# Recurrence without its backward sum, router one tile earlier, unordered shared adds, and products that keep TensorE running

**Profile.** The page is one execution under the profiler, slowest core; times in us unless marked ns, Lnnn a source line. Parts: engine busy times, 40 slices in busy tenths (PEclk is TensorE's granted clock), DMA queues, the critical chain, the costliest instruction groups (busy, mean ns, idle before and its releaser), DMA issues.

```text
span 678.6 us, 12477 instructions
## 1 busy us (share of the span) xinstructions
PE 608.5 (90%) x3728; PEld 378.4 (56%) x3729; DVE 469.1 (69%) x961; ACT 466.3 (69%) x680; POOL 162.2 (24%) x192
## 2 busy tenths in 40 slices
PE   5696989976988999886995999999999999999984
PEld 2342334434645666544653666666666666666653
DVE  1898998799857568776855767768677686733330
ACT  1688964977494564567847778687787877866661
POOL 2060000000022212766233222222222222222222
PEclk9899899988989899998997999999999999999997
DMA  8990005010002811345844443112221221121112
GB/s 287 375 314 0 1 0 206 32 46 17 1 8 55 324 13 21 107 82 145 315 93 118 121 154 85 31 31 31 31 31 32 34 36 31 31 32 16 17 16 23
DMA packets 26448, 56.74 MB, mean 84 GB/s; under 512 B 3344, under 2 KB 22672, under 8 KB 25008
## 3 DMA queue, kind: packets, MB, share of 16 engines
q1 hardware_dynamic: 16896, 44.74, 19.4%
q0 software_dynamic: 9520, 11.61, 11.1%
HBM read 37.44 MB, written 18.89 MB: 83 GB/s over the span
## 4 chain that ended last, share of the span: by engine, by line
PE 60%; DVE 15%; ACT 8%; issue 7%; POOL 5%; DMA 5%; POOLq 0%; SPq 0%; DVEq 0%; ACTq 0%
PE ps L1421 28%; PE ps L1444 14%; PE ps L1455 5%; POOL moved_rows L572 4%; PE ps L1344 4%; PE ps L1318 2%; PE ps L1379 2%; DMA out_rows<-yb,idx 2%; DVE weight_slots L944 2%; ACT h_T L734 1%; DVE work L1187 1%; DVE weight_slots L1043 1%; DVE weight_slots L940 1%; PE ps L1412 1%; DVE h_T L1210 1%
## 5 line engine op out<-in xcount | busy, mean ns | idle before, releaser
L1421 PE MATMUL ps<-weight_slots,xT 128*128 (+1 forms) x1320 | 279.6, 368 | 4.6 <-ACT weight_slots L681 3.0
L1421 PEld LDWEIGHTS ps<-weight_slots,xT 128*128 128x128 f16 x1320 | 130.0, 99 | 135.1 <-issue 8.7
L552 POOL DMA_INDIRECT out_rows<-yb,idx x55 | 87.3, 1586 | 355.6 <-ACT yb L730 288.4
L1444 PE MATMUL ps<-weight_slots,h_T 128*128 (+1 forms) x1155 | 140.0, 278 | 18.7 <-DVE h_T L1213 18.7
L1444 PEld LDWEIGHTS ps<-weight_slots,h_T 128*128 128x128 f16 x1155 | 112.1, 99 | 35.6 <-issue 14.9
L1187 DVE TENSOR_TENSOR work<-work,ps 128x938 f32<-128x938 f32 x55 | 62.2, 1131 | 61.9 <-PE ps L1421 52.7
L1210 DVE TENSOR_TENSOR h_T<-ps,h_T 128x896 f16<-128x896 f32 x55 | 59.9, 1089 | 54.9 <-ACT h_T L734 54.7
L725 ACT ACTIVATE work<-work 128x938 f32<-128x938 f32 x55 | 54.1, 984 | 53.8 <-DVE work L1187 53.8
L673 ACT ACTIVATE weight_slots<-weight_slots,wscale (+1 forms) x64 | 56.8, 893 | 21.0 <-DVE wscale L904 16.3
L666 ACT ACTIVATE xT<-ps 128x512 f16<-128x512 f16 x55 | 32.8, 596 | 52.8 <-PE ps L1412 52.7
L720 ACT ACTIVATE work<-ps,gup_inv 128x938 f32<-128x938 f32 x55 | 57.0, 1037 | 10.3 <-PE ps L1421 10.2
(11 more groups left out here) (202 smaller groups left out, 654.0 us busy)
## 6 DMA issues: line engine op xcount, KB each, us to landing
weight_slots<-in_experts SPq DMA_DIRECT2D x9, 2900.0 KB, 10.7
moved_rows<-weight_slots SPq DMA_DIRECT2D x1, 5070.0 KB, 29.1
xin<-moved_rows SPq DMA_DIRECT2D x39, 130.0 KB, 2.1
weight_slots<-in_x_t SPq DMA_DIRECT2D x4, 512.0 KB, 7.3
out_rows<-work SPq DMA_DIRECT2D x16, 128.0 KB, 1.8
weight_slots<-in_w_in_t SPq DMA_DIRECT2D x1, 1024.0 KB, 10.3
weight_slots<-in_w_out SPq DMA_DIRECT2D x1, 1024.0 KB, 10.9
out_rows<-yb,idx POOLq DMA_INDIRECT x55, 3.8
```

Of the source, the lines that this page charges most:

```text
L552: G.indirect_dma_start(out, bass.IndirectOffsetOnAxis(ap=idx[:, u:u + 1], axis=0), yb[:, u, :], None, compute_op=ALU.add).then_inc(added, 16)
L1421: ins = M(bank(2 * which + b, 0, HALF), xT[:, part, c, :], Wh[:, bass.ds(at + (a + low * I + b * HALF), HALF)], start=(c == 0 and part == ...
L1444: M(bank(6, 0, D), h_T[:, part, c, :], Wh[:, bass.ds(at + (a + low * DU), D)], start=(c == 0 and part == 0 and low == 0), stop=False)
```

**Starting point.**

- time, median of 3 runs: 679.11 us (678.61 to 681.8)
- the profiled execution: own time, span: 680.38 us, 678.6 us
- busy: TensorE, VectorE, ScalarE, GpSimd: 608.5, 469.1, 466.3, 162.2 us
- chain that ended last: TensorE, VectorE, ScalarE, GpSimd, DMA: 60%, 15%, 8%, 5%, 5%
- TensorE products of an expert tile (L1421, L1444, L1455): 279.6 + 140.0 + 57.0 us over 55 tiles, 8.7 us each
- first shared tile's product starts, first routed tile is turned: 159.66 us, 319.66 us

**Reference program.**

```python
# layer 0
xs = (x * ys) @ cond_weight * d                  # per batch
x1 = x + quant(gelu(quant(xs) @ Wq_in + b_in)) @ Wq_out + b_out
# layer 1, recurrence over the sequence
f, i = sigmoid(x1 @ Wf + bf), sigmoid(x1 @ Wi + bi)
log_ret = log(f / (f + i + EPS) + EPS)
C = cumsum(log_ret, axis=1)
scaling[s] = exp(C[last] - C[s - 1])             # C[-1] = 0
hid = cumsum(scaling * i / (f + i + EPS) * (x1 @ Wh + bh)) + exp(C) * cond
# layer 1, experts: 938 hidden features each
out = x1 + swiglu(hid, shared)
p, sel = top_k(softmax(hid @ gate_w.T), 2)
out += sum over the 2 chosen e of p_e / (p_0 + p_1 + 1e-8) * swiglu(hid, expert[e])
```

**Change tried.** Six parts. (1) 22 products whose result is not used stand ahead of layer 0's first product, and an activation on a tile that is no longer needed calls Gelu early. (2) The backward scan of the recurrence is gone: the forward sum and its last value, given to the exponential as a per-partition bias, stand in for it; ScalarE's calls in the recurrence are reordered, and so are TensorE's last recurrence step and the turning of the first rows, with 12 more unused products. (3) The second batch's terms are split in two functions around the tile's other VectorE work. (4) `weigh` and `place` run one tile earlier, the sends with them, and the last four rows' preparation later. (5) The shared tiles' adds take their row numbers directly and no longer wait for each other. (6) The scaling of experts 0 and 1 is spread over tiles 12 to 17.

```diff
-MAXIMA = {10: ((0, 0, 1), (0, 0, 0), (0, 1, 1)), 11: ((0, 1, 0), (1, 0, 1), (1, 1, 1)), 12: ((1, 0, 0), (1, 1, 0))}
-OWN = {11: 0, 12: 1}
+MAXIMA = {10: (((0, 0, 1),), ((0, 1, 1),), ((0, 0, 0), (0, 1, 0))), 11: (((1, 0, 1),), ((1, 1, 1),), ((1, 0, 0),)),
+          12: ((), (), ((1, 1, 0),))}
+OWN = {11: 0, 13: 1}
-SENDS = {9: range(0, T), 10: range(T, TOPK * T)}
+SENDS = {8: range(0, T), 9: range(T, TOPK * T)}
-ROWS = {2: 4, 5: 8, 7: 12}
+ROWS = {2: 4, 5: 8, 9: 12}
-LOGITS, CHOOSE, WEIGH, PLACE = 5, 6, 8, 9
+LOGITS, CHOOSE, WEIGH, PLACE = 5, 6, 7, 8
...
+            def add_shared(i, u):
+                pool.wait_ge(y_ready, i + 1)
+                G.indirect_dma_start(out, bass.IndirectOffsetOnAxis(ap=rowid[:, i:i + 1].bitcast(U32), axis=0), yb[:, u, :],
+                                     None, compute_op=ALU.add).then_inc(shared_added[u], 16)
...
-                    add(k - 2, (k - 2) % RING)
+                    add_shared(k - 2, (k - 2) % RING)
...
+                    if n == max(ROWS.values()):
+                        pool.wait_ge(meta_ready, T)
+                        pool.wait_ge(rows_ready, T)
...
+            A(dinv[:, 0, 0:1], dinv[:, 0, 0:1], ACT.Gelu)
...
-                A(fgate[:, c, t], fgate[:, c, t], ACT.Exp).then_inc(exps_ready, 1)
+                A(fgate[:, c, t], fgate[:, c, t], ACT.Exp, bias=hT[:, c, (batch + 1) * SEQ - 1:(batch + 1) * SEQ],
+                  scale=-1.0).then_inc(back_ready, 1)
...
-            exp_first(0, 0)
-            weight_high(SHARED_SLOT, 0, (7,))
             gates(4)
             drain_x1r(4)
-            exp_back(0, 0)
-            exp_first(0, 1)
-            exp_back(0, 1)
-            for n in (5, 6):
-                gates(n)
-                drain_x1r(n)
-            drain_rows(0)
-            gates(7)
+            for c in range(DC):
+                exp_back(0, c)
+            for c in range(DC):
+                exp_first(0, c)
+            weight_high(SHARED_SLOT, 0, (7,))
+            gates(5)
+            drain_x1r(5)
+            drain_x1r(6)
+            drain_rows(0, 2)
+            gates(6)
+            logs(1, 0)
             drain_x1r(7)
             drain_x(0)
-            for c in range(DC):
-                logs(1, c)
+            gates(7)
+            drain_rows(2, 2)
+            logs(1, 1)
...
-                    if k >= 2 + RING:
-                        act.wait_ge(added, (k + 1 - RING) * 16 + 16)
+                    if k >= 2 + RING:
+                        act.wait_ge(shared_added[(k - 2) % RING], (k - 2) // RING * 16)
                     drain_y(k - 2, (k - 2) % RING)
...
-                back = fgate[:, c, t][:, ::-1]
-                then(V.tensor_tensor_scan(back, back, gsum_whole(batch, c)[:, ::-1], 0.0, ALU.add, ALU.subtract))
-                V.tensor_tensor(fgate[:, c, t], fgate[:, c, t], gsum_whole(batch, c), ALU.subtract)\
-                    .then_inc(info_ready, 1)
+                V.tensor_copy(fgate[:, c, t][:, 0:1], log_sum[:, 0:1])
+                V.tensor_tensor(fgate[:, c, t][:, 1:SEQ], past, log_sum[:, 1:SEQ], ALU.add).then_inc(info_ready, 1)
...
+            pe.wait_ge(x0_ready, 5)
+            pe.wait_ge(consts, 12)
+            for _ in range(22):
+                M(bank(4), ident_h[:], ident_h[:].unsqueeze(1).to_broadcast([P, 4, P]), start=True, stop=True)
             pe.wait_ge(win_ready, 4)
...
-            for n in range(NB * DC):
+            for n in range(NB * DC - 1):
                 recurrence(n)
-            pe.wait_ge(gates_done, NB * DC - 1)
-            pe.wait_ge(hid_ready, DC)
-            turn_rows(0)
-            pe.wait_ge(gates_done, NB * DC)
+            pe.wait_ge(gates_done, NB * DC - 2)
+            keep_warm(3, 12)
+            pe.wait_ge(hid_ready, DC)
+            pe.wait_ge(x1r_ready, T - 2)
+            turn_rows(0, 2)
+            recurrence(NB * DC - 1)
+            pe.wait_ge(gates_done, NB * DC - 1)
             pe.wait_ge(x1r_ready, T)
...
                 gate(k, shared, k == 0)
+                if k == 0:
+                    pe.wait_ge(gates_done, NB * DC)
+                    turn_rows(2, 2)
                 up(k, shared, k == 0)
```

More of the change, by code:

```diff
@@ L76 @@
 LOW_STEPS = {2: ((), (), (0,)), 3: ((1,), (2,), (3,)), 4: ((4,), (5,), (6, 7))}
+SHARED_ADDS = [(T - 1 - u) // RING + 1 for u in range(RING)]
 FIRST_LATE = 2
 SPLIT_TO = ROUTED + E - FIRST_LATE
-MAXIMA = {10: ((0, 0, 1), (0, 0, 0), (0, 1, 1)), 11: ((0, 1, 0), (1, 0, 1), (1, 1, 1)), 12: ((1, 0, 0), (1, 1, 0))}
-OWN = {11: 0, 12: 1}
[L83 to L86, removed]
+MAXIMA = {10: (((0, 0, 1),), ((0, 1, 1),), ((0, 0, 0), (0, 1, 0))), 11: (((1, 0, 1),), ((1, 1, 1),), ((1, 0, 0),)),
+          12: ((), (), ((1, 1, 0),))}
+OWN = {11: 0, 13: 1}
+HIGH_AT = {12: (((0, 0),), ((0, 1),), ((0, 2),)), 13: (((0, 3),), (), ((0, 4), (0, 5))),
+           14: (((0, 6),), (), ((0, 7), (1, 0))), 15: (((1, 1),), (), ((1, 2), (1, 3))),
+           16: (((1, 4),), (), ((1, 5),)), 17: (((1, 6),), (), ((1, 7),))}
+LOW_AT = {12: ((), ((0, 0),), ()), 13: (((0, 1),), ((0, 2),), ((0, 3),)),
+          14: (((0, 4),), ((0, 5),), ((0, 6),)), 15: (((0, 7),), ((1, 0),), ((1, 1), (1, 2))),
+          16: (((1, 3),), (), ((1, 4),)), 17: (((1, 5),), (), ((1, 6), (1, 7)))}
 HALVES = SEQ // BLK
@@ L273, in scale_of, with row_at @@
             return wscale_one if isinstance(v, int) and v == 2 else wscale
+        def row_at(t):
+            return (6 + t, D) if t < 2 else (4 if t < 4 else t // 2 % 2, t % 2 * D)
         def unit_views(slot, n):
@@ L335, in adaln_ffn_moe @@
         exps_ready = sem("exps_ready")
+        back_ready = sem("back_ready")
+        terms_ready = sem("terms_ready")
         hid_ready = sem("hid_ready")
@@ L383, in adaln_ffn_moe @@
         added = sem("added")
+        shared_added = [sem(f"shared_added{u}") for u in range(RING)]
         ld_x = [sem(f"ld_x{b}") for b in range(NB)]
@@ L470, in _ @@
                 load_x(j, j % RING)
-            sp.wait_ge(added, 16 * (KT + 2))
+            for v in range(RING):
+                sp.wait_ge(shared_added[v], 16 * SHARED_ADDS[v])
+            sp.wait_ge(added, 16 * (KT - T + 2))
         @block.gpsimd
@@ L548, in add @@
                 pool.wait_ge(y_ready, i + 1)
-                pool.wait_ge(added, (i + 2) * 16)
-                pool.wait_ge(idx_ready, i + 1)
+                pool.wait_ge(added, (i + (2 - T)) * 16)
+                pool.wait_ge(idx_ready, i + (1 - T))
                 pool.sem_inc(add_turn, 1)
@@ L553, in add @@
                                      None, compute_op=ALU.add).then_inc(added, 16)
+            def add_shared(i, u):
+                pool.wait_ge(y_ready, i + 1)
+                G.indirect_dma_start(out, bass.IndirectOffsetOnAxis(ap=rowid[:, i:i + 1].bitcast(U32), axis=0), yb[:, u, :],
+                                     None, compute_op=ALU.add).then_inc(shared_added[u], 16)
             for k in range(T):
                 if k == 2:
+                    pool.wait_ge(added, 2 * 16)
                     for u in range(4):
@@ L559, in _ @@
                 if k >= 2:
-                    pool.wait_ge(meta_ready, k - 1)
-                    add(k - 2, (k - 2) % RING)
+                    add_shared(k - 2, (k - 2) % RING)
                 if k == PLACE:
@@ L573, in _ @@
                                          rows[:, t, :], None).then_inc(sent, 16)
-            for steps, splits in (((ROUTED, SPLIT_TO), True), ((SPLIT_TO, LAST), False)):
+            for u in range(RING):
+                i = ROUTED * RING + (u - 1)
+                if i < T:
+                    add_shared(i, i % RING)
+                else:
+                    if i == T:
+                        for v in range(RING):
+                            pool.wait_ge(shared_added[v], 16 * SHARED_ADDS[v])
+                    add(i, i % RING)
+                if u == 1:
+                    full_max(FIRST_LATE + 1)
+            for steps, splits in (((ROUTED + 1, SPLIT_TO), True), ((SPLIT_TO, LAST), False)):
                 with pool.Fori(*steps) as q:
@@ L654, in exp_first @@
                 t = slice(batch * SEQ, (batch + 1) * SEQ)
-                act.wait_ge(logs_run, batch * DC + c + 1)
+                act.wait_ge(back_ready, batch * DC + c + 1)
                 A(hT[:, c, t], hT[:, c, t], ACT.Exp).then_inc(exps_ready, 1)
@@ L673, in weight_high, with drain_rows @@
                     A(hi, src, ACT.Copy, scale=scale_of(v)[:, n % 2:n % 2 + 1]).then_inc(high_done, 1)
-            def drain_rows(t0):
-                for t in range(t0, t0 + 4):
+            def drain_rows(t0, n=4):
+                for t in range(t0, t0 + n):
                     act.wait_ge(rowt_done, t - t % 2 + 2)
@@ L680, in drain_rows @@
                         act.wait_ge(rows_ready, t - 3)
-                    A(hrow[:, t % 4, :], bank(t // 2 % 2, t % 2 * D, D), ACT.Copy).then_inc(rows_raw, 1)
+                    A(hrow[:, t % 4, :], bank(*row_at(t), D), ACT.Copy).then_inc(rows_raw, 1)
             gates(0)
```

(108 more changed lines are left out.)

**Predicted.** From the first shared tile on, TensorE's products were taken to set the pace, about 8.7 us a tile; gains come where it idles or runs at half clock. 6 + 7.5 + 1.8 + 2.5 + 3 + 1.5, about 22 us, gave 657 us, range 649 to 667.

**Outcome.** Run time went down by 3.1%.

The changed kernel took 658.7 us (median of four runs, 657.67 to 659.29), where the kernel before took 679.78 us in four runs beside it. The ratio is 0.9685, with a 95% interval of 0.9665 to 0.9705: 3.15% faster. The profiled execution took 657.67 us, with a span of 655.9 us. TensorE's busy time is nearly the same, 608.1 us against 608.5, although 34 unused products came in, which took 7.7 us (22 in 4.91, 12 in 2.75): the other products took some 8 us less, at a mean granted clock of 0.980 instead of 0.962. The 22.7 us of span are idle time of TensorE that is gone.

What follows compares the result with a forecast made beforehand.

Steps and rivals of the forecast that it cites:

- a free buffer of the ring: Ordered adds held up behind the sends: ScalarE waits for a buffer, TensorE behind it 8.2 us; unordered adds win 7.5 us.
- The router one tile earlier: Row sends one tile earlier: TensorE's 6.5 us wait for the first routed tile should vanish, leaving little new; 6 us counted.
- The prediction's way to the other side: New waits from ScalarE's added work before the first Silu and GpSimd's wait for the last rows amid sends; near 684 us.
- Layer 0: Its first 3.6 us run at half clock; products ahead of them, in an idle stretch, give back 1.8 us.
- The recurrence: Ahead of the first shared tile two backward scans leave the path, about 4.5 us; less work added there, 2.5 us.
- The early tiles: Shared tiles 0 to 4, where VectorE holds TensorE up: scans and the multiplication moved forward give perhaps 3 us.
- The idle time from 260 to 305 us: TensorE idles 4.9 us in this stretch; perhaps 1.5 us more was to be won there.

**Why the time came out near the forecast, and which step was wrong.**

Forecast were 657 us and a gain of some 22 us; measured were 658.7 us, 21.1 us less than the kernel before, and 22.7 us less span. The sum held, but one step of it named the wrong wait, and several terms were off in both directions. This is what the stretches gave in the two profiled executions, beside what had been counted for them:

| up to | lead won there, us | counted, us |
|---|---|---|
| end of layer 0 | 2.2 | 1.8 |
| tile 0 | 2.8 | 2.5 |
| tile 5 | 1.0 | 3 |
| tile 9 | 2.8 | 0 |
| tile 10 | -4.0 | 0 |
| tile 15 | 4.4 | 1.5 |
| tile 17 | 2.4 | 6 |
| tile 20 | 10.9 | 7.5 |

That the total is right to about 1 us is in part luck: what two terms had too much, others had too little.

**Main cause.** About half of the gain, 7 to 12 us by the ratios below, is a wait of TensorE that went away when GpSimd's program was cleared. GpSimd works through one program in order. In the kernel before, its reduction of expert 2's weight maxima over all partitions stood behind add 15, and each add waited until the one ahead had landed. The maxima were ready at 345.8 us, the reduction ran at 358.6; VectorE waited 11.3 us for it, ScalarE 10.8 for the scale, and TensorE 8.2 for the copies that stand behind that scaling in ScalarE's program. With the adds unordered the reduction ran at 332.6, right behind its maxima. Three experiments bear this out. With the order alone put back into the changed kernel, the ratio to before went from 0.9685 (0.9720 in a second session) to 0.9822, and TensorE waited 7.8 us in its trace. With the order put back and the reduction moved ahead of add 13, the kernel took 662.10 us against 662.02 for the changed kernel on the same chip. And in the kernel before, with its ordered adds and late sends, moving that reduction alone gave a ratio of 0.9817 (0.9773 to 0.9861).

The Trainium skill, "PSUM — Partial Sum Buffer", section "Engine vs sequencer instructions", says that the queues of ScalarE, VectorE and GpSimd are strictly first in, first out. The trace agrees: the reduction started 12.8 us after its input was ready, straight behind the add ahead of it.

**The step that was wrong.** The prediction said that ScalarE waits for a free buffer of the ring, and TensorE behind it for 8.2 us. The place and the culprit (ordered adds behind the sends) were right, and the size was near (7.5 us counted, 10.9 won there); the wait was another. Had it been the buffers, moving the reduction could not have helped, and it gave 1.8%; and with ordered adds and the early reduction nothing was lost against the changed kernel (662.10 and 662.02 us). The trace before would have told: in that stretch the waits list `wscale` and `all_max` as releasers, with 10.8 and 11.3 us, and no wait of ScalarE for an add. The chain of waits misleads here: it leads from the landing of add 15 to ScalarE's copy of `yb` at 361.03 us, but ScalarE's idle time had ended with the scale at 360.04 us.

**The router one tile earlier: counted with 6 us, too large.** The mechanism was right. The sends began at 251.07 instead of 269.73 us, and TensorE no longer waited 6.5 us for the first routed tile; with the router back at its old tiles that wait returned, 5.6 us. But with the last rows' preparation moved to tile 9 TensorE waited 3.1 us there (0.9 with router and rows back at their old tiles), and the lead falls from 8.8 to 4.8 us; and at tile 16 expert 0's halves were now the last to come, 2.6 us. With the router and these rows put back, the kernel took 0.9702 of before (0.9666 to 0.9739) against 0.9685 (0.9665 to 0.9705): a net gain of this part is not shown. The prediction's way to the other side was new waits opened on ScalarE and GpSimd as long as those taken away; new ones came, of 3.1 and 2.6 us.

**Layer 0: counted with 1.8 us, about right.** The lead is 2.2 us when layer 0 is done, and without the 22 products its stretch took 1.7 us more. The granted clock was 1.00 from the first product on, where it was 0.50 in the kernel before and 0.52 in the changed kernel without these products. The effect lies within the noise of the times; it is shown by the traces alone.

**The recurrence: counted with 2.5 us ahead of tile 0.** The lead grows by 5.0 - 2.2 = 2.8 us there, but this pair of executions flatters it: tile 0 began at 154.64 us in this execution of the changed kernel, at 157.64 in another one, and at 156.52 to 158.26 in four variants with the same recurrence, against 159.66 in the kernel before and 158.48 in its variant with the reduction moved. So a gain of 2.5 us is not shown. No run took the backward scan's removal apart from the reordering, so the share of each is not shown.

**The early tiles: counted with 3 us, too large.** From tile 0 to tile 5 the lead grew by 1.0 us (159.66 and 154.64 to 207.11 and 201.09). That is less than the removed scans of 2.2 us each would suggest; what held these tiles up in their place is not shown.

**The rest.** The idle time from 260 to 305 us was counted with 1.5 us, too small: from tile 10 to tile 15 the lead grows from 4.8 to 9.2 us, and TensorE's idle time there went from 4.9 to 1.1 us. From tile 5 to tile 9 it grows by 2.8 us, for which nothing was counted. In these stretches act the spread of the scaling over more tiles, the split of the second batch's terms and the clock; they were not separated.

**What to carry to other kernels.**

When an engine waits long for a small result, look at what stands ahead of its producer in that engine's program, not only at what the producer reads: one reduction of 0.4 to 0.9 us, moved ahead of a queue of waiting adds, was worth 1.8%, where this large change as a whole gave 3.15%. Follow a wait upstream through the list of releasers to the last engine before naming its cause; a sum can come out right with the wrong wait in it. And when a chain is moved earlier, count what must move to make room: here the rows that made room cost 3.1 us of the 6.5 that were won, and the next input in line came 2.6 us late.

**What the runs showed of the hardware that was not expected.**

An ordered indirect add of 128 rows let the next one follow 4.4 to 4.9 us after its issue when little else moved, but 11.3 and 10.1 us when a load of an expert's weights (2,900 KB, landing in some 11 us) was under way; with ordered adds in the changed kernel the same spacing was 10.7 and 9.8 us. The Trainium skill, "DMA: Bandwidth & Descriptors", section "Queues, rings and completion order", says that each DMA engine takes turns between its queues packet by packet. The longer landings beside a load fit that; no run here took the load away.

TensorE's granted clock after the same idle time can differ from one execution to the next. In two profiled executions of the changed kernel TensorE stood still for 3.9 us near 140 us, with the same work ahead; these are the stretches behind it, first of the one profiled first, then of the other.

```profile
142.00:154.00 12.00, 9.63 (x40) 4.95 (x40) 11.53 (x24) 8.55 (x17) 0.00 (x0) 1.00 0.13 44
```

```profile
142.00:154.00 12.00, 10.32 (x30) 4.95 (x31) 10.95 (x23) 6.42 (x14) 0.00 (x0) 0.72 0.13 44
```

With a granted clock of 1.00 the 12 unused products of the recurrence took 2.75 us, with 0.72 they took 5.09 us, and tile 0 began at 154.64 and 157.64 us. In four variants, each with the same 3.9 us of idle time ahead, these 12 products took 3.84, 4.44, 4.77 and 5.03 us; so the profile shown here as the one after is the most favourable of the six at this place. A difference of up to 3 us between two executions can come from this alone.
